# A four-part change of order in an eight-core transformer kernel: weight loads held until the following slot's last projection, and two splits and a halving moved

## What was changed

Four edits. SyncE waits, after the value windows of slot `s`, until the last projection (chunk 5) of slot `s+1` is done, and only then goes on. ScalarE's split of chunk 2 stands behind `gelu` and not ahead of the square of chunk 3. On GpSimd the scaling of query chunk 1 stands ahead of the split of weight chunk 1. Projections are issued as two halves from slot 4 on, not from slot 2.

```diff
@@ SyncE, in the loop over the slots
                     if s == 1:
                         sp.wait_ge(D["stored"], 32)
                     window_values(s)
+                    sp.wait_ge(projected[5], min(s + 2, SLOTS))
                     if i == 0:
                         tail_piece(1, s)
                     for c in ((2, 3, 0), (1, 4, 5), (), ())[t]:
@@ TensorE, project(s, c)
-                    n = CHUNK // 2 if s > 1 and (s % 2 == 0) == (c >= 4) else CHUNK
+                    n = CHUNK // 2 if s > 3 and (s % 2 == 0) == (c >= 4) else CHUNK
@@ ScalarE, in the loop over p
                     at(deviation, p - 3)
-                    split_next(p, 2)
                     at(square_chunk, p, 3)
                     at(gelu, p - 3)
+                    split_next(p, 2)
                     split_next(p - 1, 5)
@@ GpSimd, in the loop over p
                     at(scale_heads, p - 1, 0)
+                    at(scale_heads, p - 1, 1)
                     split_next(p - 1, 1)
-                    at(scale_heads, p - 1, 1)
                     split_next(p - 1, 5)
```

## The program it belongs to

```python
x = L0_attn_x                                   # (4, 512, 128)
x = _layernorm(x + _L0_attn_ref(x, ...))        # linear recurrence over time
x = _layernorm(x + _L0_ffn_ref(x, ...))         # six layers, below
x = _layernorm(x + _L1_attn_ref(x, ...))        # full attention with a tanh clamp
x = _layernorm(x + _L1_ffn_ref(x, ...))
# _L0_ffn_ref, DEPTH = 6, HEADS = 16, DIM_HEAD = 64, WINDOW = 32:
for i in range(DEPTH):
    x = attn_layer(shift_tokens(x), Wqkv[i], q_scale[i], k_scale[i], Wo[i]) + x
    x = ffn_layer(shift_tokens(x), ln_g[i], ln_b[i], W1[i], b1[i], W2[i], b2[i]) + x
# attn_layer: q, k, v = split(x @ Wqkv); q, k normalised per head, times q_scale/k_scale
# and turned by rotary tables; attention within windows of 32 and the window before;
# times Wo
```

## Baseline

| what | value |
|---|---|
| time, median of 3 runs | 526.32 us (524.79 to 528.24) |
| the profiled execution | 528.78 us, span 526.6 us on its slowest core |
| spans of the 8 cores | 521.6 to 526.6 us |
| TensorE matmul busy | 491.2 us, 93% |
| GpSimd busy | 309.2 us, 59% |
| an ordinary slot, 164.7 to 180.5 us | TensorE busy 15.80 of 15.80 us |
| GpSimd adding the sine parts, L1373 | 1286 ns each |
| GpSimd splitting a weight chunk, L1353 | 1283 ns each |
| GpSimd scaling heads, L1379 | 1044 ns each |
| TensorE waiting for scaled heads, L372, 70 to 420 us | 2.0 us in 5 waits, longest 0.9 |
| TensorE waiting at L332, output ps_o, for nothing shown ("issue"), 30 to 70 us | 3.2 us, once |
| GpSimd's table waiting for the scales' transfer, L1366 | 6.0 us in 5 waits |

### Profiler output for the unedited kernel

How to read it: one execution, slowest core, us unless ns; L and a number is a source line. 1 busy time by engine, 2 the same in 40 slices (tenths; PEclk the granted TensorE clock), 3 DMA queues, 4 the chain that set the end, 5 groups by cost and what they waited for, 6 DMA issues and landing times.

```text
span 526.6 us, 20025 instructions; the slowest of 8 cores (521.6 to 526.6 us)
## 1 busy us (share of the span) xinstructions
PE 491.2 (93%) x7966; PEld 420.7 (80%) x7966; DVE 409.0 (78%) x721; ACT 424.8 (81%) x918; POOL 309.2 (59%) x288
## 2 busy tenths in 40 slices
PE   4758799999999999999999999999999898989995
PEld 1546698999989999898998999989998786845554
DVE  3777599899998999988999899998999644443343
ACT  3455489888988889988899888998888776699995
POOL 5665487855797559885588765896755100006640
PEclk9959899999999999999999999999999998989999
DMA  6935433334554333453334543335532200000000
GB/s 166 213 95 136 112 86 102 92 108 109 85 124 124 109 98 82 125 151 85 112 71 120 154 115 88 80 100 155 141 98 57 69 3 1 1 2 1 0 2 10
DMA packets 28283, 47.14 MB, mean 90 GB/s; under 512 B 5152, under 2 KB 7072, under 8 KB 28192
## 3 DMA queue, kind: packets, MB, share of 16 engines
q1 hardware_dynamic: 28192, 45.87, 34.4%
HBM read 20.29 MB, written 0.13 MB: 39 GB/s over the span
## 4 chain that ended last, share of the span: by engine, by line
PE 29%; POOL 29%; issue 29%; ACT 5%; DVE 4%; DMA 2%; SPq 1%; POOLq 0%; ACTq 0%; DVEq 0%
POOL qk L1373 14%; POOL qk L1379 8%; POOL w_split L1353 6%; DMA raw<-in_wqkv 2%; PE ps_s L545 2%; PE ps_s L419 2%; PE ps_f L460 2%; PE ps_o L557 2%; PE ps_f L437 2%; POOL table L1366 2%; PE ps_s L395 2%; PE ps_gg L557 1%; PE ps_gg L545 1%; PE ps_gg L496 1%; PE ps_gg L334 1%
## 5 line engine op out<-in xcount | busy, mean ns | idle before, releaser
L1373 POOL TENSOR_TENSOR qk<-products 128x512 f32<-128x512 f32 x96 | 122.4, 1286 | 69.2 <-DVE xs_low L1019 67.2
L1379 POOL TENSOR_TENSOR qk<-qk,rnorm 128x512 f32<-128x512 f32 x96 | 98.4, 1044 | 39.0 <-ACT rnorm L762 35.7
L1071 DVE TENSOR_TENSOR products<-ps_gg,table 128x1024 f32<-128x1024 f32 x71 | 85.0, 1216 | 2.1 <-ACT square L753 1.7
L711 ACT ACT_TABLE_LOAD x53 | 68.0, 1283 | 1.7 <-PEq L1493 0.7
L1392 POOL TENSOR_TENSOR v_block<-v_block 128x514 f32<-128x514 f32 x21 | 24.3, 1155 | 74.3 <-ACT v_block L886 73.2
L1077 DVE TENSOR_REDUCE norm<-square 128x8 f32<-128x512 f32 x96 | 62.9, 676 | 0.9 <-ACT square L753 0.8
L1353 POOL TENSOR_TENSOR w_split<-raw,w_split 128x512 fp32r<-128x512 f32 x36 | 46.1, 1283 | 10.3 <-ACT w_split L735 10.3
L332 PE MATMUL ps_gg<-w_split,xs_high 128*128 128x512 f32 (+1 forms) x139 | 50.5, 363 | 0.7 <-issue 0.6
L753 ACT ACTIVATE square<-ps_gg 128x512 f32<-128x512 f32 x71 | 42.2, 594 | 7.7 <-PE ps_gg L334 7.7
L437 PE MATMUL ps_f<-oT,tail 128*128 128x128 f32 x384 | 48.3, 280 | 0.0
L419 PE MATMUL ps_s<-v_block,pT 128*32 128x128 f32 (+1 forms) x1824 | 47.3, 257 | 0.0
(11 more groups left out here) (246 smaller groups left out, 1264.6 us busy)
## 6 DMA issues: line engine op xcount, KB each, us to landing
v_block<-v SPq DMA_DIRECT2D x144, 128.0 KB, 2.4
raw<-in_wqkv SPq DMA_DIRECT2D x42, 256.0 KB, 4.6
tail<-in_tail SPq DMA_DIRECT2D x24, 272.0 KB, 4.5
v_block<-v SPq DMA_DIRECT2D x84, 64.0 KB, 2.0
v_block<-v_block SPq DMA_DIRECT2D x2, 512.0 KB, 9.7
qks<-in_qks SPq DMA_DIRECT2D x6, 128.0 KB, 5.7
tail<-in_last SPq DMA_DIRECT2D x4, 176.0 KB, 3.4
rope<-in_rope SPq DMA_DIRECT2D x1, 512.0 KB, 7.6
```

Source lines behind the costliest of these rows:

```text
L711: nc.scalar.preload_act_table_set(name)
L1071: nc.vector.tensor_tensor(products[:, c, :, :].rearrange("p k (h e) -> p k h e", e=E), heads(bank_of(s, c)).unsqueeze(1).to_broadcast([P, ...
L1373: nc.gpsimd.tensor_tensor(split(qk[:, c, :]), split(products[:, c, 0, :]), split(products[:, c, 1, :])[:, :, ::-1, :], ALU.add).then_inc(a ...
L1379: nc.gpsimd.tensor_tensor(part, part, rnorm[:, s % 2, c, :].unsqueeze(2).to_broadcast([P, 8, E]), ALU.mult).then_inc(scaled[c], 1)
```

## A guess before measuring

TensorE was taken to set the pace in the layers' slots (15.80 us each), so its waits count in full: 526.3 + 27 (stalls) + 7 (clock) - 4 (early gain) - 2 (query chunk 1) = 554 us, range 543 to 565.

## Timing with the edit

Run time went up by 10.9%.

The change made the kernel slower: 584.12 us (582.16 to 584.81) against 526.8 us in the same series, a ratio of 1.109 with a 95% interval of 1.105 to 1.113. That is 57 us more, where 28 were forecast, and lies outside the range. No engine has much more to do: GpSimd is busy for 308.9 us (309.2 before) and ScalarE for 425.8 us (424.8).

What follows compares the result with a forecast made beforehand.

Steps and rivals of the forecast that it cites:

- The direction: Whole kernel: slower by over 1%, chance 0.93; within 1% 0.04, faster by over 1% 0.03.
- the stall: Turns to slots 8, 12, 16 and 20: TensorE waits 6.8 us each for late scales, 27 us in all.
- The clock: Behind each of the four stalls: lowered granted clock loses about 1.7 us, put at 7 us for four.
- The early gain: Idle stretch at 58 us, while weights are moved, may go: 3.2 us and 1.7 of clock, say 4 us gained.
- the splits' gain of 2: Turns: scaling query chunk 1 earlier can return 2.0 us of waits.
- The halves left out in two slots give nothing: Projections, two slots: no gain, since a halved one took as long start to start as a whole one, 0.78 us.
- The waits that the forecast meant: Waits at the turns, 2.0 us, which scaling query chunk 1 earlier can return.

## Looking back

### Why the prediction was wrong

The direction, the stall and its cause were right. The size was half of the measured one, because one edit of the four, projections issued as halves from slot 4 on and no longer in slots 2 and 3, was read as free and cost nearly as much as the new wait of SyncE.

**Main cause, first half: the wait of SyncE makes the scales late.** The forecast was that SyncE, which works in one order, would issue the scales only after the last projection of slot 4i+3, and that GpSimd's table would then hold up the scaled heads that TensorE turns at the turns to slots 8, 12, 16 and 20. The trace shows it at the turn to slot 8: the scales issued at 144.29 and not 134.51 us, GpSimd idle for 11.68 us ahead of the table, TensorE idle for 7.63 us. With the wait alone added to the kernel before (526.97 us in that series), it took 556.06 us; with the scales issued ahead of the wait, the changed kernel fell from 584.12 to 554.61 us, although weights and tails were still held back.

**The sizes in it.** The stall was forecast at 6.8 us a turn (its own terms, 153.0 less 146.27, give 6.7), 27 in all. It was 5.8 to 7.6 in the changed kernel, 25.8 in all, and 5.1 to 5.5 with the wait alone, 20.8 in all. The forecast let the scales land 4.9 us after the last projection; they took 3.9 to 5.8 us from their issue at the four turns of the changed kernel and 3.2 to 3.6 with the wait alone, and these 5.0 us in all are the whole difference between the stalls of the two. The clock was forecast to cost 1.7 us a turn, from an idle stretch of 3 us. Behind a stall of 5 us it stood at 0.50 for about 6 us, some 3 us lost: 12 in four turns and not 7. The early gain was forecast at 4 us, as weights would no longer move while TensorE was idle at 58 us. With the wait alone slot 4 was 3.7 us earlier. That idle stretch was itself a wait for an instruction packet (59.21 to 60.13 us; TensorE went on at 61.67): with the wait of SyncE alone the same matmul waited 0.39 us and not 3.16. The sum for this edit was 554 us with the splits' gain of 2 in it, so 556 without, and it measured 556.06. So close a match is luck: the stalls were put 6 us too high and the clock 5 us too low.

**The step that failed: "The halves left out in two slots give nothing: a halved projection took as long from start to start as a whole one, 0.78 us."** A projection did take about as long either way, but the kernel did not. **Main cause, second half: with the halving from slot 4 on as the only edit, the kernel took 554.34 us, 27 us more.** Fewer matmuls in slots 2 and 3 mean 36 TensorE instructions (18 matmuls, each with its weight load) fewer ahead of all later slots. The instructions come in 16 KB packets, and the places in the program at which TensorE needs the next one moved by as many. In slot 7 packets now started at 134.06 and 141.59 us, within the two dense runs of small matmuls (the weighing and the scores), where they had started at 130.04 and 136.08, ahead of them; TensorE stood still for 1.05 and 2.00 us, going on about 1.5 us after each landed. Such waits came to 19 us in 18 of them, and behind both waits of 2.00 us the clock stood at 0.50 for 3.4 us. With the halves put into slot 1, and so the same number of instructions ahead of slot 4 as in the kernel before, the waits in later slots went and the kernel took 531.31 us, 5.6 us above the kernel before; the projections of slots 2 and 3 were whole in that run too. So it is the number of instructions ahead, and not the whole projections themselves. How a shift of 36 instructions makes the packets of slot 7 start 4 us later and more is open.

The Trainium skill, in the page "Runtime: NRT & Kernel Launch", section "Instruction fetch mechanics", says that instructions are refilled in blocks of 16 KiB, 256 instructions, and that crossing a block's end is mostly hidden. The packets of 16 KB agree, and so do the places of the waits: the nearest are 124 matmuls apart, with their weight loads 248 instructions, to which TensorE's waits on semaphores come. That it is hidden holds here for the kernel before and not for the one with 36 instructions fewer, where 18 waits averaged 1.06 us, and the measurement decides.

**The splits.** The forecast of 2 us gained by scaling query chunk 1 earlier was about right in size. Two pairs of kernels that differ in the moves of the two weight splits alone, 554.34 against 551.73 us and 531.31 against 528.01, put both moves together at 2.6 and 3.3 us. The intervals of the first pair just touch, those of the second lie apart. The waits that the forecast meant came to 1.4 us in the second pair; where the rest comes from is open.

Together: 29 us for the hold, 27 for the halving and 3 back for the splits give about 53 of the 57 us. The later landing of the scales with all edits together, 5.0 us over the four turns, covers the rest; why they landed later is open.

### What to carry to other kernels

When a wait is put into an engine that issues transfers in order, list everything behind it and not only what it is meant for: here it was one small transfer, for which GpSimd had waited 2.9 us already, and the wait cost 29 us. In a stream of many thousand instructions, an edit that adds or drops some on TensorE need not be local: here 36 fewer in slots 2 and 3 cost 27 us in later slots. Look at the waits with no releaser in the dense parts of all later slots, and tell such an effect from the edit's own by a kernel with as many instructions elsewhere.

### What the runs showed of the hardware

TensorE's instructions come in packets of 16 KB that took 0.9 to 2.2 us from start to landing in the stretches shown. Where one was needed within a run of small matmuls (84 in 1.96 us, 80 in 1.01 us), TensorE went on 1.28 to 1.53 us after the landing, in all 18 waits of the kernel with the halving from slot 4 on alone. The same run with no packet in it had no wait (128 matmuls in 1.49 us). The waits stand at fixed counts of matmuls from the kernel's start, the same on all eight cores. Where a packet starts late, the wait is longer: at one and the same matmul early on it was 2.85 us (ending at 60.88) in the changed kernel without SyncE's wait, and 0.38 us (ending at 56.59) with it, where the weights moved later. The packet itself took 0.91 us in the first (58.67 to 59.58) and 1.23 in the second (53.87 to 55.10), but started 0.6 us after TensorE had stopped in the first and 2.3 us before it in the second. The DMA engines' share was 0.82 in the 2 us from 56 us on in the first and 0.01 in the 2 us from 54 us on in the second; that this traffic made the packet start late was not tried.

The granted clock fell to 0.50 behind idle times of 5 and 7.6 us, each time; behind 5 us it stayed there for about 6 us. Behind one of 2.0 us it fell in some cases only: with the halving alone it did behind both waits of 2.00 us (ending at 144.37 and 353.37) and not behind those of 1.71 us, while in the changed kernel it stayed at 1.00 behind a wait of 2.00 us that ended at 454.21.
